# An attention buffer arena reused by the expert tiles, filled by a transposing DMA

## The edit

The attention buffers (qst, kst, pT, parts, rest, ct, wsh, vaug) become views of one tensor, arena. In the expert stage tile i has a slot of 264 float32 a partition in it. SyncE fills the slot by a transposing DMA straight from DRAM into the layout that the up-projection reads, and the two metadata columns into places of their own; it waits only for its own previous loads. The row copy of ScalarE, the transposes on TensorE and the copies of xT and meta_id on VectorE are left out. The up-projection addresses its moving operand by the loop's register. VectorE writes the scaled output into the tile's slot; GpSimd copies it to ys and scatters from there, after the previous scatter has landed. The matmuls that keep TensorE busy are twice as many of half the width.

```diff
--- before.py
+++ after.py
@@ -44,11 +44,13 @@
 HIGH_AT = ((0, 1), (0, 3), (1, 3), (2, 3), (4, 3), (5, 1), (5, 3), (6, 3))
 STEPS = 16
 LEAD = 6
-WARM_START, WARM_LN, WARM_MOE = 14, 18, 54
+WARM_START, WARM_LN, WARM_MOE = 14, 36, 108
 RING = 3
 EPS = 1e-5
 MAXT = 2 * N // P + E
-TN = MAXT + 3
+TN = MAXT + 1
+SLOT = 264
+ARENA = 34 * T + 2 * TT * VW
 
 
 def build(nc, x, ctxT, wqT, wkT, wvT, woT, bq, bk, bv, bo, rwT, w1, w2, out):
@@ -86,15 +88,17 @@
 
         xt = sb("xt", [P, TT, D])
         xr = sb("xr", [P, TT, D])
-        ct = sb("ct", [P, 2, KC, T])
+        arena = sb("arena", [P, ARENA])
+        qst = arena[:, 0:4 * T].bitcast(F16).rearrange("p (g h t) -> p g h t", g=4, h=2)
+        kst = arena[:, 4 * T:8 * T].bitcast(F16).rearrange("p (g h t) -> p g h t", g=4, h=2)
+        pT = arena[:, 8 * T:16 * T].rearrange("p (s j t) -> p s j t", s=2, j=4)
+        parts = arena[:, 16 * T:20 * T].bitcast(F16).rearrange("p (i c t) -> p i c t", i=4, c=PARTS)
+        rest = arena[:, 20 * T:22 * T].rearrange("p (a t) -> p a t", a=2)
+        ct = arena[:, 22 * T:26 * T].rearrange("p (a c t) -> p a c t", a=2, c=KC)
+        wsh = arena[:, 26 * T:34 * T].bitcast(F16)
+        vaug = arena[:, 34 * T:34 * T + 2 * TT * VW].rearrange("p (a k n) -> p a k n", a=2, k=TT)
         xn = sb("xn", [P, TT, D])
         xnT = sb("xnT", [P, KC, T])
-        parts = sb("parts", [P, 4, PARTS, T], F16)
-        rest = sb("rest", [P, 2, T])
-        qst = sb("qst", [P, 4, 2, T], F16)
-        kst = sb("kst", [P, 4, 2, T], F16)
-        vaug = sb("vaug", [P, 2, TT, VW])
-        pT = sb("pT", [P, 2, 4, T])
         pvs = sb("pvs", [P, T])
         attn = sb("attn", [P, TT, D])
         attnT = sb("attnT", [P, KC, T])
@@ -130,24 +134,17 @@
         tab = sb("tab_tiles", [P, 2, E + 1], I32)
 
         wst = sb("wst", [P, 4 * HID])
-        wsh = sb("wsh", [P, 8 * HID], F16)
         whl = [sb(f"whl{q}", [P, 8 * HID], F16) for q in range(2)]
 
         hf = xt[:].rearrange("p a b -> p (a b)")
         hh = xnT[:].rearrange("p a b -> p (a b)").bitcast(F16)[:, 0:HID]
         hl = xnT[:].rearrange("p a b -> p (a b)").bitcast(F16)[:, HID:2 * HID]
-        xrow = sb("xrow", [P, XW])
-        xrow2 = xn[:, 0]
-        xrow16 = xrow2.bitcast(F16)
-        xT = sb("xT", [P, 4 * P], F16)
-        meta_cw = sb("meta_cw", [P, 1])
-        meta_in = sb("meta_in", [P, 1], U32)
-        meta_id = sb("meta_id", [P, 1], U32)
+        meta_cw = sb("meta_cw", [P, TN])
+        ys = sb("ys", [P, XW + 1])
         iota_t = sb("iota_t", [P, TN])
         tt_f = wst[:, 0:2 * TN * (E - 1)].rearrange("p (a t e) -> p a t e", a=2, e=E - 1)
         tt_s = wst[:, 2 * HID:2 * HID + 7 * TN].rearrange("p (a t) -> p a t", a=7)
         tile_tab = sb("tile_tab", [P, 2, TN], I32)
-        ys = pvs[:, 0:D]
         bvc = pvs[:, 0:KC * P].rearrange("p (c n) -> p c n", c=KC)
 
         A = ps("A", [P, RING, T])
@@ -157,10 +154,10 @@
         M = [A[:, RING - 1, :], M1[:], M2[:]]
         bank, freed = ring_plan()
 
-        names = """cin cin_k cin_q x_in xr_in ct_in bn ag lnv_s y0 nw xn_s xnT_ps xnT_sb qk_ps raw hi lo
+        names = """ys_s cin cin_k cin_q x_in xr_in ct_in bn ag lnv_s y0 nw xn_s xnT_ps xnT_sb qk_ps raw hi lo
             v_ps v_sb bvc bo_ps bo_s a_done red b_done exp pv pve pvt rec_s attn_g attnT_ps attnT_sb o_ps x1_s xb
             x1_st bn2 ag2 lnv2 y02 nw2 xn2_s xh xl xn2T_ps xn2T_sb lgT_ps lgT_sb lg_ps rtc ex cw_s rank_ps
-            slot idw sct maxT neg fin warm_src ones_s kst_top top_src rw_zero tabs padd w_s w_h w_l wprep xrow_in xrow_s t_ps xT_s
+            slot idw sct maxT neg fin warm_src ones_s kst_top top_src rw_zero tabs padd w_s w_h w_l wprep xcol_in
             s1 gelu hh_s hl_s s2 y_s meta scat ponce wgt plc passed""".split()
         S = {k: sem("s_" + k) for k in names}
         st_part = [sem(f"s_st{i}") for i in range(4)]
@@ -181,8 +178,15 @@
             c = eng.value_load(tab[0:1, 1, e:e + 1], min_val=0, max_val=N)
             eng.dma_start(rows_d[bass.ds(c + e * REGION, P)], pad_row[:]).then_inc(S["padd"], 16)
 
+        def x_of(i, k):
+
+            at = bass.ds(i * SLOT + k * (P // 2), P // 2)
+            return arena[:, at].bitcast(F16)
+
+        def y_of(i, width):
+            return arena[:, bass.ds(i * SLOT, width)]
+
         A4 = M[1].rearrange("p (q j r) -> p q j r", q=TT, j=4)
-        XT16 = M1[:].bitcast(F16)[:, 0:4 * P]
 
         def rows_of(m):
             return M[m].rearrange("p (a n) -> p a n", a=2)
@@ -295,32 +299,31 @@
             def row_at(i):
                 return sp.value_load(tile_tab[0:1, 0, bass.ds(i, 1)], min_val=0, max_val=E * REGION - P)
 
-            def load_row(i, at):
-                if not isinstance(i, int) or i:
-                    wait(sp, S["xrow_s"], i)
-                sp.dma_start(xrow[:], rows_d[bass.ds(at, P), 0:XW]).then_inc(S["xrow_in"], 16)
-
-            def load_meta(i):
+            def load_tile(i):
 
                 at = row_at(i)
                 e = sp.value_load(tile_tab[0:1, 1, bass.ds(i, 1)], min_val=0, max_val=E - 1)
-                wait(sp, S["y_s"], 2 * i + 2)
-                sp.dma_start(meta_cw[:], rows_d[bass.ds(at, P), bass.ds(e + W_CW, 1)],
+                if not isinstance(i, int):
+                    wait(sp, S["xcol_in"], i * 16)
+                sp.dma_start_transpose(y_of(i, XW).bitcast(F16).rearrange("p (c n) -> p c n", c=4),
+                                       rows_d[bass.ds(at, P), 0:XW].bitcast(F16)).then_inc(S["xcol_in"], 16)
+                if not isinstance(i, int):
+                    wait(sp, S["meta"], i * 32)
+                sp.dma_start(meta_cw[:, bass.ds(i, 1)], rows_d[bass.ds(at, P), bass.ds(e + W_CW, 1)],
                              allow_slow_non_contiguous=True).then_inc(S["meta"], 16)
-                sp.dma_start(meta_in[:], rows_d[bass.ds(at, P), W_ID:W_ID + 1].bitcast(U32),
+                sp.dma_start(arena[:, bass.ds(i * SLOT + XW, 1)], rows_d[bass.ds(at, P), W_ID:W_ID + 1],
                              allow_slow_non_contiguous=True).then_inc(S["meta"], 16)
 
-            at0, at1, at2 = (row_at(i) for i in range(3))
             last = sp.value_load(tab[0:1, 0, E:E + 1], min_val=8, max_val=MAXT)
             wait(sp, S["padd"], 16 * E)
             wait(sp, S["sct"], 16 * 2 * TT * B)
-            load_row(0, at0)
-            load_row(1, at1)
-            load_row(2, at2)
-            with sp.Fori(0, last) as i:
-                load_row(i + 3, row_at(i + 3))
-                load_meta(i)
-            wait(sp, S["xrow_in"], last * 16 + 48)
+            wait(sp, S["pve"], 4 * B)
+            wait(sp, S["wprep"], 32 * E)
+            load_tile(0)
+            with sp.Fori(1, last) as i:
+                load_tile(i)
+            wait(sp, S["xcol_in"], last * 16)
+            wait(sp, S["meta"], last * 32)
             wait(sp, S["scat"], last * 16 + 16)
 
 
@@ -488,9 +491,12 @@
                 with pool.Fori(lo, hi) as i:
 
 
-                    wait(pool, S["y_s"], 2 * i + 4)
-                    pool.indirect_dma_start(out, bass.IndirectOffsetOnAxis(meta_id[:, 0:1], axis=0), ys, None,
-                                            compute_op=ALU.add).then_inc(S["scat"], 16)
+                    wait(pool, S["y_s"], i + 3)
+                    wait(pool, S["scat"], i * 16 + 16)
+                    pool.tensor_copy(ys[:], y_of(i, XW + 1)).then_inc(S["ys_s"], 1)
+                    wait(pool, S["ys_s"], i + 1)
+                    pool.indirect_dma_start(out, bass.IndirectOffsetOnAxis(ys[:, XW:XW + 1].bitcast(U32), axis=0),
+                                            ys[:, 0:XW], None, compute_op=ALU.add).then_inc(S["scat"], 16)
 
             expert(0, 0, True)
             expert(1, 1, False)
@@ -695,21 +701,12 @@
                 pad(act, e)
             last = act.value_load(tab[0:1, 0, E:E + 1], min_val=8, max_val=MAXT)
 
-            def row_copy(i):
-                act.wait_ge(S["xrow_in"], 16 * i + 16)
-                if not isinstance(i, int) or i:
-                    act.wait_ge(S["t_ps"], i)
-                copy(xrow2, xrow[:]).then_inc(S["xrow_s"], 1)
-
-            row_copy(0)
-            row_copy(1)
             with act.Fori(0, last) as i:
                 for k in range(2):
                     act.wait_ge(S["s1"], 2 * i + k + 1)
                     act.wait_ge(S["hl_s"], 2 * i + k + 1)
                     nc.scalar.activation(hf[:, T * k:T * k + T], A[:, k, :], ACT.Gelu,
                                          scale=1.0 / WSC).then_inc(S["gelu"], 1)
-                row_copy(i + 2)
 
 
         @block.vector
@@ -1019,19 +1016,14 @@
 
 
             dve.wait_ge(S["qk_ps"], 4 * B)
-            v.memset(xT[:], 0.0).then_inc(S["xT_s"], 1)
             v.memset(hh, 0.0).then_inc(S["hh_s"], 2)
             v.memset(hl, 0.0).then_inc(S["hl_s"], 2)
-            v.memset(ys, 0.0).then_inc(S["y_s"], 2)
-            dve.wait_ge(S["xT_s"], 1)
+            v.memset(rec[:], 0.0).then_inc(S["y_s"], 2)
```

(36 more changed lines are left out.)

## What the kernel has to compute

```python
x = x + attention(layernorm(x), ctx, ctx)          # 16 heads of 16, biases on q, k, v, o
xf = layernorm(x)
probs = softmax(xf @ router_w.T)                   # 8 experts
topv, topi = top_k(probs, 2); topv = topv / (topv.sum() + 1e-09)
cw = (one_hot(topi) * topv[..., None]).sum(axis=1)
h = gelu(einsum('td,edh->teh', xf, w1))            # 256 -> 1024
y = einsum('teh,ehd->ted', h, w2)                  # 1024 -> 256
x = x + einsum('te,ted->td', cw, y)
```

## Baseline

| | |
|---|---|
| time, median of 3 runs | 993.85 us (993.29 to 999.48) |
| the profiled execution | 990.14 us, its span 988.5 us |
| PE / DVE / ACT / POOL busy | 92% / 68% / 50% / 43% of the span |
| first to last up-projection of the expert stage | 586.66 to 967.42 us |
| granted TensorE clock, 620 to 900 us | 1.00 |
| GpSimd, one float32 tensor_scalar of 128 x 512 | 617 ns |

### One profiled run, no edit

How to read it: one execution, slowest core, us unless ns; L and a number is a source line. 1 busy time by engine, 2 the same in 40 slices (tenths; PEclk the granted TensorE clock), 3 DMA queues, 4 the chain that set the end, 5 groups by cost and what they waited for, 6 DMA issues and landing times.

```text
span 988.5 us, 24702 instructions
## 1 busy us (share of the span) xinstructions
PE 905.0 (92%) x8246; PEld 538.4 (54%) x8247; DVE 668.2 (68%) x1555; ACT 493.7 (50%) x961; POOL 423.3 (43%) x419
## 2 busy tenths in 40 slices
PE   7699999999989989899997689999999999999994
PEld 3122333333333333332332349988989999898994
DVE  4688898998988989879794345554555455445553
ACT  3087877877768768677786212222223222222221
POOL 5073443763736637546555432232323223222322
PEclk9599999999999999999999789999999999999998
DMA  6644272553825535418225233355353534353332
GB/s 161 214 133 149 82 247 72 168 182 98 266 70 173 198 103 177 154 51 288 57 86 227 96 110 43 48 128 129 53 128 44 129 51 109 66 127 49 46 50 32
DMA packets 95181, 118.51 MB, mean 120 GB/s; under 512 B 31060, under 2 KB 83828, under 8 KB 92052
## 3 DMA queue, kind: packets, MB, share of 16 engines
q0 software_dynamic: 20720, 68.07, 24.7%
q1 hardware_dynamic: 71312, 47.58, 18.0%
q10 hardware_dynamic: 3092, 2.15, 0.7%
HBM read 69.29 MB, written 48.17 MB: 119 GB/s over the span
## 4 chain that ended last, share of the span: by engine, by line
PE 65%; DVE 19%; DMA 8%; issue 3%; ACT 1%; POOL 1%; SPq 1%; POOLq 0%; DVEq 0%; ACTq 0%
PE PV L1373 16%; PE A L1360 15%; DVE mx L758 11%; PE PV L1219 9%; PE A L1194 7%; DMA meta_in<-rows_d 4%; PE M L1094 4%; PE Bp L1205 3%; DVE xn L750 2%; PE M L1103 2%; PE M L1138 2%; PE M L1122 1%; PE M L1348 1%; DVE stats L722 1%; PE M L1146 1%
## 5 line engine op out<-in xcount | busy, mean ns | idle before, releaser
L758 DVE TENSOR_REDUCE mx<-A 128x1 f32<-128x512 f32 x512 | 335.7, 679 | 65.3 <-PE A L1194 63.2
L645 ACT ACTIVATE pT<-Bp 128x512 f32<-128x512 f32 x512 | 287.7, 597 | 133.4 <-PE Bp L1205 131.6
L492 POOL DMA_INDIRECT out_rows<-pvs,meta_id x68 | 113.1, 1663 | 282.9 <-DVE pvs L1051 271.3
L710 ACT ACTIVATE xt<-A 128x512 f32<-128x512 f32 x136 | 81.3, 597 | 259.0 <-DVE xnT L1044 246.9
L1373 PE MATMUL PV<-whl,xnT 128*128 128x256 f16 x1632 | 189.4, 273 | 11.2 <-DVE xnT L1044 11.2
L1360 PE MATMUL A<-xT,whl 128*128 128x128 f16 x3264 | 193.4, 219 | 2.8 <-DVE xT L1034 2.0
L1360 PEld LDWEIGHTS A<-xT,whl 128*128 128x128 f16 x3264 | 187.2, 98 | 5.8 <-issue 3.2
L1194 PE MATMUL A<-kst,qst 48*128 48x512 f16 x512 | 168.3, 398 | 20.5 <-DVE mx L758 12.6
L1373 PEld LDWEIGHTS PV<-whl,xnT 128*128 128x128 f16 x1632 | 156.5, 98 | 29.6 <-DVE xnT L1044 12.5
L1205 PE MATMUL Bp<-qst,kst 50*128 50x512 f16 x512 | 164.8, 388 | 6.0 <-ACT pT L645 4.9
L1194 PEld LDWEIGHTS A<-kst,qst 48*128 48x128 f16 x512 | 34.4, 94 | 210.1 <-DVE mx L758 132.6
(11 more groups left out here) (155 smaller groups left out, 867.0 us busy)
## 6 DMA issues: line engine op xcount, KB each, us to landing
wst<-in_w POOLq DMA_DIRECT2D x16, 1024.0 KB, 8.9
wsp<-wsh POOLq DMA_DIRECT2D x16, 1024.0 KB, 6.2
whl<-wsp POOLq DMA_DIRECT2D x8, 2048.0 KB, 9.4
xrow<-rows_d SPq DMA_DIRECT2D x71, 128.0 KB, 2.2
ct<-in_ctxT SPq DMA_DIRECT2D x8, 512.0 KB, 4.7
scr_k<-parts SPq DMA_DIRECT2D x32, 128.0 KB
kst<-scr_k SPq DMA_DIRECT2D x64, 64.0 KB, 2.0
scr_q<-parts SPq DMA_DIRECT2D x32, 128.0 KB
```

The lines of the kernel that those rows point to most:

```text
L492: pool.indirect_dma_start(out, bass.IndirectOffsetOnAxis(meta_id[:, 0:1], axis=0), ys, None, compute_op=ALU.add).then_inc(S["scat"], 16)
L645: nc.scalar.activation(pT[:, s % 2, HEADS[j], :], Bp[:, j % 2, :], ACT.Exp, scale=DH ** -0.5 / UP ** 2).then_inc(S["exp"], 1)
L710: nc.scalar.activation(hf[:, T * k:T * k + T], A[:, k, :], ACT.Gelu, scale=1.0 / WSC).then_inc(S["gelu"], 1)
L758: v.tensor_reduce(mx[:, S_ // 4 % 2, head, qt:qt + 1], A[:, bank["a", k], :], AX.X, ALU.max).then_inc(S["red"], 1)
```

## Timing with the edit

Change in run time: +0.48%.

| | before | changed |
|---|---|---|
| median | 992.91 us (988.43 to 1004.34, 20 runs) | 997.32 us (993.8 to 1017.84, 20 runs) |
| ratio changed / before | | 1.0048, 95% interval 1.0025 to 1.0072 |
| profiled execution, span | 990.14 us, 988.5 us | 1011.28 us, 1009.4 us |

The kernel became half a per cent slower; 972 us were predicted. The profiled execution is one of the slower ones, 14 us above the median: around 800 us a scatter landed in 16.7 us and the weight reload beside it in 19.1 us, and TensorE stood still for 9.0 us.

A forecast was written before the change was run, and what follows sets the result against it. TensorE was taken to set the pace of 68 tiles in the expert stage, with the scatter cycle keeping up. 993.85 - 11 (transposes) - 10 (reload stalls) - 1 (start) gave about 972 us, range 960 to 1015.

The forecast's parts named there:

- Leaving out the transposes saves 0.16 us a tile, 11 us: Expert stage: of the removed work only 0.16 us before the down-projection lies on the path, times 68 about 11 us.
- The six tiles behind a reload no longer wait for metadata, 10 us: Expert stage: loads running tiles ahead remove six delays by late metadata after weight reloads, 6 x 1.74, about 10 us.
- At the start the copy, turn, copy chain becomes one load, 1 us less: Start of the expert stage: one load replaces the copy, turn, copy chain, taken for 1 us.
- The scatter cycle is 3.9 us and half a microsecond of copy, 4.5 us against 5.37: GpSimd's output loop: 3.9 us to landing plus estimated half a microsecond of copy, 4.5 against a 5.37 us tile; keeps up.
- A reload delays it for one tile and it catches up: GpSimd's scatter cycle: a weight reload delays it for one tile only, then it catches up.
- The tail stays as it is: End of the kernel: the tail was claimed to stay unchanged.
- The transposing load may take twice the plain one and still not bind: SyncE's tile loads: plain 128 KB lands in 2.2 us; a transposing load may take twice that without binding.
- The strongest way to the other side: loads or register-addressed matmuls slower than a tile: Expert stage: tile say 6.1 us, 38 us added, 10 saved, about 1022 us; slower by over 1% given 0.25.

## Afterwards

### Why the prediction was wrong

The prediction was 972 us, mostly from TensorE's saved time; the kernel took 997.32, at a ratio of 1.0048 (1.0025 to 1.0072). The main cause: GpSimd scatters an output, waits until it has landed, copies the next output and scatters again. This round takes 5.25 us at best (median 5.39) beside a tile of 5.30 us, so what each of six weight reloads adds to a scatter is never made good. By the last tile the scatter runs 25 us behind VectorE (25.1 in the profiled execution, 27.9 with the reloads issued from another queue), where it ran 0.8 us behind in the kernel before. With GpSimd's copy left out the kernel took 971.6 us, and with the copy kept but no reloads it took 971.6 us as well. Both are needed for the loss, and either one removed gives back about 25 us. That these times meet the predicted 972 confirms the gain on TensorE only roughly: they come from kernels that leave out work of their own.

- *Leaving out the transposes saves 0.16 us a tile, 11 us.* Right in kind, the size too small: a tile went from 5.53 to 5.30 us, 68 x 0.23 = 16 us. The trace of before has 0.23 us too, from the start of the transposes to the start of the down-projection (648.27 to 648.50).
- *The six tiles behind a reload no longer wait for metadata, 10 us.* Right for TensorE, if a little large: a tile there took 7.27 us before; now the scaled outputs keep a spacing of 5.3 us across most reloads. From the first to the last scaled output 382.4 us passed before and 359.7 in an undisturbed trace of the kernel with its reloads in another queue: 22.7 us, of which 67 x 0.23 = 15 are the transposes and 7 the stalls. But the delay of the reload had not gone. It moved to the scatter, where it appears as a lag that grows by about 3 to 3.7 us each time.
- *At the start the copy, turn, copy chain becomes one load, 1 us less.* It was not seen. From the last scatter of the router's rows to the first scaled output 17.5 us passed before and 17.1 to 19.3 in the six traces with the transposing load.
- *The scatter cycle is 3.9 us and half a microsecond of copy, 4.5 us against 5.37.* This is the step that failed (and its two terms add up to 4.4). It left out the time between the end of the instruction that fills the buffer and the start of the scatter, 0.82 us; copy and landing took 0.40 and 4.03 us, close to what was assumed. The trace of before had the missing term: the scaling ended at 979.25 and the scatter started at 980.07. It held the whole warning too: the last two scatters stood 5.37 us apart (974.70 and 980.07) with the landing of the first as what VectorE waited for between them, and for 29 of the 68 tiles VectorE waited for a landing. The old chain was already almost as long as a tile.
- *A reload delays it for one tile and it catches up.* Wrong for the same reason: with 0.05 us of slack a delay of 3.5 us would need 70 tiles. With the copy left out the slack was 0.7 to 0.9 us and the lag was gone in five tiles. With only the token number copied about half of the tail stayed (13.2 us, 987.1 us).
- *The tail stays as it is.* Wrong: behind the last scaled output came five scatters instead of one.
- *The transposing load may take twice the plain one and still not bind.* Mostly right, but not free. The loads of one tile took 4.85 us in their loop (3.84 with a plain load), so they gain only 0.45 us a tile on TensorE. With a plain load in its place the kernel took 987.6 us, some 10 us less, while the lag still reached 21 us. The Trainium skill, Advanced Engine Details and Errata, X-Bar Transpose (TRN2), says that transposing DMAs are as fast as regular ones. This loop of 128 KB loads does not show it: the difference is 1.0 us a tile, and the issuing instruction alone takes 1.23 us instead of 0.34.
- *The strongest way to the other side: loads or register-addressed matmuls slower than a tile.* Neither happened. The loads' loop of 4.85 us stayed below the tile, and the 48 matmuls whose address comes from a register took 2.84 us, as the 48 with a fixed address did. The real adverse way, the output chain, was priced and dismissed.

Undoing the output part alone, with VectorE waiting for the scatter and writing its buffer, was no cure: 1012.4 us, because the chain (5.59 us there) then stands in the tile's loop.

### What to carry to other kernels

When a stage is sped up, write down the full round of every serial loop beside it, from start to start in the trace (landing, copy, and the gap from the copy to the next issue), and compare it with the new period. A loop that merely keeps up has no slack, and a disturbance of it lasts until the end. A decoupled output buffer turns stalls into lag; it helps only if the drain behind it is clearly faster than the producer.

### What the runs showed of the hardware

- The gap from the end of the write that fills the buffer to the start of GpSimd's indirect DMA was 0.80 to 0.84 us in most tiles, behind GpSimd's own copy (128 x 257 or 128 x 1) as behind VectorE in the kernel before. In the two runs where GpSimd waited for VectorE with two semaphore waits ahead of the scatter (without the copy, and with VectorE writing the scatter's buffer) it was 0.97 us.
- A 2 MB weight reload delayed a scatter of 128 KB from ScalarE's queue no less than from GpSimd's own: it landed in 6.1 to 9.0 us beside the six reloads of the one, and in 6.9 to 7.5 us beside five of the other (16.9 beside the sixth, in the disturbed stretch), instead of about 4.0 us.
- The transposing DMA took 1.23 us to issue from SyncE, a plain one of the same bytes 0.34 us.
- GpSimd's copy of 128 x 257 took 0.40 us in most tiles, that of 128 x 1 still 0.18 us at least and 0.24 in the median.
- 48 matmuls of 128 columns took 2.84 us with the moving operand's address fixed and the same with it from a register.
